# Feed-forward and attention block on eight cores: tiles of 128 rows in place of halves of 256, with the engines' programs written out

### What is the reference?

```python
# x: (8, 512, 128); 16 heads of 8; hidden 352; window of 128 keys back
def _layernorm(x):                      # eps 1e-5
    return (x - mean(x)) / sqrt(var(x) + eps)
def _L0_ffn_ref(x, theta, phi, theta_noise, phi_noise):
    real = x @ cos(theta + theta_noise)
    imag = x @ sin(phi + phi_noise)
    return sqrt(real * real + imag * imag)
def attention(x, wq, wk, wv, wo):
    q, k, v = x @ wq, x @ wk, x @ wv     # 16 heads of 8
    q, k = apply_rope(q), apply_rope(k)
    mask = (j <= i) & (i - j <= 128)
    probs = softmax(where(mask, q k^T * 8 ** -0.5, min))
    return (probs @ v) @ wo
def _L0_attn_ref(x, ...):
    h = x + attention(layernorm(x, ln1_g, ln1_b))
    n = layernorm(h, ln2_g, ln2_b)
    return h + (silu(n @ w1) * (n @ w3)) @ w2
x = x + 0.5 * _L0_ffn_ref(_layernorm(x))
x = x + _L0_attn_ref(_layernorm(x))
x = x + 0.5 * _L0_ffn_ref(_layernorm(x))
```

### What does the change do?

The unit becomes a tile of 128 rows (the front end takes tiles 0, 1, and 2 with 3). Attention has ten steps, five groups of blocks by two head-group pairs, and a group may straddle two tiles. The first tile of x is centred by a matmul with the matrix I - 1/128 and multiplied by the uncentred weights; the other tiles still use centred weights, which the same matrix makes. The angle reduction is shorter, the rotation of tile 1 takes q and k together, the spreading of the values goes from VectorE to ScalarE. The fillers inside the loop and behind it are gone and 22 `keep_warm` stay in the front end. Tiles 1 to 3 pass through the hidden layer behind the last step. The loops are replaced by a written list of calls for each engine. Of ScalarE's list only the end is shown, and the tile versions of helpers are as those of the halves with 128 rows.

```diff
 P = 128
-HALVES = 2
-HALF = SEQ // HALVES
-HT = HALF // P
+TILES = SEQ // P
 QUADS = HEADS // 4
 BQ = 32
 NJ = SEQ // BQ
-HJ = HALF // BQ
+TJ = P // BQ
 WIN = P + BQ
 VC = 4 * (HD + 1)
 CHUNKS = 3
@@ -34,28 +32,28 @@
 THETA = 10000.0
 NEG = -1e30
 UP_FLOOR = -43.0
-GROUPS = (((0, 1, 2, 3), (4, 5), (6, 7)), ((8, 9, 10), (11, 12, 13), (14, 15)))
-STEPS = tuple((hf, a, g) for hf in range(HALVES) for a in range(2) for g in range(3))
+TWO_PI = 2 * float(np.float32(3.1415925))
+UNITS = ((0, 1), (1, 2), (2, 4))
+GROUPS = ((0, 1, 2, 3), (4, 5, 6), (7, 8, 9), (10, 11, 12), (13, 14, 15))
+STEPS = tuple((g, a) for g in range(len(GROUPS)) for a in range(2))
 NS = len(STEPS)
-COLS = dict(g1=0, b1=1, g2=2, b2=3, qmask=4, vmask=8, corner=12)
+SLOT = (0, 4, 0, 4, 0)
+PIECES = (((0, 4, 0),), ((4, 3, 0), (0, 1, 3)), ((1, 2, 0), (4, 2, 2)), ((6, 1, 0), (0, 3, 1)))
+COMPLETE = (2, 6, 8, 10)
+POOL_NORMS, POOL_GATES, POOL_POWERS = 2, 2, 2
 PACK = 5 * P + 12 + 2 * BQ
-PIECES = (slice(0, 2), slice(2, 3))
-SPARE_COLS = 224
-FILL = (5, 5, 3, 3, 3, 3, 3, 3, 3, 0, 3, 3)
-PLACE = dict(
...
-            g.memset(averages[:], 1.0 / P).then_inc(averages_made, 1)
+            g.memset(centre[:], -1.0 / P).then_inc(centre_zeroed, 1)
+            pool.wait_ge(centre_zeroed, 1)
+            g.affine_select(out=centre[:, :], in_=centre[:, :], compare_op=ALU.not_equal, fill=1.0 - 1.0 / P, base=0,
+                            pattern=[[-1, P]], channel_multiplier=1).then_inc(centre_made, 1)
...
+            ones_columns()
             power(1)
-            rope_k(0)
-            y_tiles(0)
-            rope_q(1)
-            rope_k(1)
-            y_tiles(1)
+            power(2)
+            residual_input(0)
+            residual_input(1)
+            norm1(2)
+            residual_input(2)
+            residual_input(3)
+            rope_both()
+            rope_one(0)
+            rope_one(1)
+            residual_sum(0)
             norm2(0)
-            residual_sum(0)
-            gate()
+            gate(0)
             residual_sum(1)
+            power_2(0)
+            norm2(1)
+            residual_sum(2)
+            residual_sum(3)
+            gate(1)
+            power_2(1)
...
+            exp(8, 0)
+            exp(8, 1)
+            o_copy(2)
+            exp(9, 0)
+            exp(9, 1)
+            attn_T(1)
+            turned_x2(0)
             o_copy(3)
-            attn_T(1)
-            turned_x(1, 0)
-            half_rstd(1, 0)
-            h_scale(1)
-            square(1, 0)
+            h_ln(1)
+            square_2(0)
+            h_exp(1)
+            x2_ln(0)
+            x2_exp(0)
+            attn_T(2)
+            mag2_ln(0)
+            attn_T(3)
+            mag2_exp(0)
             normed2T(1)
-            magnitude(1, 0)
+            h_ln(2)
+            h_exp(2)
+            h_ln(3)
+            h_exp(3)
+            normed2T(2)
             sigmoid_exp(1)
+            normed2T(3)
             sigmoid_ln(1)
             sigmoid_out(1)
-            turned_x(1, 1)
-            half_rstd(1, 1)
-            square(1, 1)
-            magnitude(1, 1)
+            sigmoid_exp(2)
+            sigmoid_ln(2)
+            sigmoid_exp(3)
+            sigmoid_out(2)
+            sigmoid_ln(3)
+            sigmoid_out(3)
...
             def angle_weights():
                 dve.wait_ge(angles_in, 16)
                 v.scalar_tensor_tensor(out=ang[:, 0, :], in0=raw[:, 0, :], scalar=math.pi / 2, in1=raw[:, 1, :],
                                        op0=ALU.add, op1=ALU.add)
                 v.tensor_tensor(ang[:, 1, :], raw[:, 2, :], raw[:, 3, :], ALU.add).then_inc(angle_step, 1)
                 dve.wait_ge(angle_step, 1)
                 big = 1.5 * 2 ** 23
-                v.tensor_scalar(turns[:], ang[:], 1 / (2 * math.pi), big, ALU.mult, ALU.add).then_inc(angle_step, 1)
+                v.tensor_scalar(whole[:], ang[:], 1 / (2 * math.pi), big, ALU.mult, ALU.add)
+                v.tensor_scalar(turns[:], ang[:], 1 / (2 * math.pi), None, ALU.mult).then_inc(angle_step, 1)
                 dve.wait_ge(angle_step, 2)
-                v.tensor_scalar(turns[:], turns[:], big, None, ALU.subtract).then_inc(angle_step, 1)
-                dve.wait_ge(angle_step, 3)
-                v.scalar_tensor_tensor(out=ang[:], in0=turns[:], scalar=-6.28125, in1=ang[:],
-                                       op0=ALU.mult, op1=ALU.add).then_inc(angle_step, 1)
-                dve.wait_ge(angle_step, 4)
-                v.scalar_tensor_tensor(out=ang[:], in0=turns[:], scalar=-(2 * math.pi - 6.28125), in1=ang[:],
-                                       op0=ALU.mult, op1=ALU.add).then_inc(angle_step, 1)
-                dve.wait_ge(angle_step, 5)
-                v.tensor_scalar(ang[:], ang[:], float(np.float32(3.1415925)), -float(np.float32(3.1415925)),
-                                ALU.min, ALU.max).then_inc(angles_ready, 1)
...
+                v.scalar_tensor_tensor(out=ang[:], in0=whole[:], scalar=big, in1=turns[:],
+                                       op0=ALU.subtract, op1=ALU.subtract).then_inc(angles_ready, 1)
...
+            def square():
+                dve.wait_ge(spec_mm[0], 1)
+                v.tensor_copy(spectrum[:], SPEC_BANK[0][:, 0:2 * P]).then_inc(sq_dve, 1)
+                dve.wait_ge(sq_dve, 1)
+                v.tensor_tensor(sq[:, 0, 0], spectrum[:], spectrum[:], ALU.mult).then_inc(sq_dve, 1)
+            x_stats_(0)
             angle_weights()
-            x_stats_(0)
+            x_stats_(1)
+            x_stats_(2)
             centred_weights()
-            x_stats_(1)
-            dve.wait_ge(idents_made, 1)
-            v.tensor_copy(ident_r[:], ident[:]).then_inc(ident_r_made, 1)
-            power(0, 0)
-            add_magnitude(0, 0, xt, x1)
+            square()
+            power()
+            x1_(0)
             x1_stats_(0)
+            x1_(1)
+            x1_stats_(1)
             norm1(0)
-            add_magnitude(0, 1, xt, x1)
-            x1_stats_(1)
+            x1_(2)
+            x1_stats_(2)
+            norm1(1)
             rotate(0, 0)
-            rope_q()
+            rope_first(0)
             rotate(0, 1)
-            split_heads((2, 3))
-            norm1(1)
+            rope_first(1)
+            last_heads()
+            rotate_both()
             maximum(0, 0)
             maximum(0, 1)
-            spread_values()
-            for u in range(NS):
-                if u + 1 < NS:
-                    maximum(u + 1, 0)
-                    maximum(u + 1, 1)
-                turn(u, 0)
-                turn(u, 1)
-                if at("rot", u):
-                    rotate(1, 0)
-                    rotate(1, 1)
-                if at("attn", u):
-                    normalise(0)
-                if at("h", u):
-                    residual(0)
-                if at("up", u):
-                    clamp_up(0)
-                    weight_up(0)
+            maximum(1, 0)
+            maximum(1, 1)
+            turn(0, 0)
+            rotate(2, 0)
+            rotate(2, 1)
+            turn(0, 1)
+            turn(1, 0)
+            turn(1, 1)
+            maximum(2, 0)
+            maximum(2, 1)
+            maximum(3, 0)
+            maximum(3, 1)
+            turn(2, 0)
+            turn(2, 1)
+            turn(3, 0)
+            maximum(4, 0)
+            maximum(4, 1)
+            maximum(5, 0)
+            normalise(0)
+            maximum(5, 1)
+            turn(3, 1)
+            turn(4, 0)
+            maximum(6, 0)
+            residual(0)
+            h_stats_(0)
+            maximum(6, 1)
+            turn(4, 1)
+            maximum(7, 0)
+            turn(5, 0)
+            maximum(7, 1)
+            turn(5, 1)
+            turn(6, 0)
+            turn(6, 1)
+            turn(7, 0)
+            clamp_up(0)
+            maximum(8, 0)
+            weight_up(0)
             normalise(1)
+            maximum(8, 1)
+            turn(7, 1)
+            maximum(9, 0)
+            maximum(9, 1)
+            turn(8, 0)
+            turn(8, 1)
+            turn(9, 0)
             sum_x2(0)
+            turn(9, 1)
+            normalise(2)
             residual(1)
-            norm2(1)
-            power(1, 0)
+            h_stats_(1)
+            x2_stats_(0)
+            normalise(3)
+            residual(2)
+            h_stats_(2)
+            residual(3)
+            h_stats_(3)
+            norm2(2)
             clamp_up(1)
+            norm2(3)
+            x3_(0)
             weight_up(1)
-            add_magnitude(1, 0, x2, x3)
-            gate()
+            clamp_up(2)
+            clamp_up(3)
+            weight_up(2)
+            weight_up(3)
             sum_x2(1)
-            power(1, 1)
-            add_magnitude(1, 1, x2, x3)
+            gate(2)
+            x2_stats_(1)
+            gate(3)
+            sum_x2(2)
+            x2_stats_(2)
+            sum_x2(3)
+            x2_stats_(3)
+            x3_(1)
+            power_2(2)
+            power_2(3)
```

(383 more changed lines are left out.)

788 lines of the change are left out of this document (351 added, 437 removed).

### What does the profiler show before the change?

How to read it: one execution, slowest core, us unless ns; L and a number is a source line. 1 busy time by engine, 2 the same in 40 slices (tenths; PEclk the granted TensorE clock), 3 DMA queues, 4 the chain that set the end, 5 groups by cost and what they waited for, 6 DMA issues and landing times.

```text
span 93.4 us, 1988 instructions; the slowest of 8 cores (90.1 to 93.4 us)
## 1 busy us (share of the span) xinstructions
PE 76.3 (82%) x810; PEld 53.5 (57%) x810; DVE 52.5 (56%) x138; ACT 39.6 (42%) x95; POOL 14.2 (15%) x30
## 2 busy tenths in 40 slices
PE   1679896899979999999999699619997988949600
PEld 0135642656765878877788478408787764817300
DVE  0084546693997299566768471852360664684240
ACT  2218585740243166761343060351393157570540
POOL 6004130037000390000000000180008030000000
PEclk9999999999999999999999957997599999999995
DMA  0889300000000000000000000000000000001001
GB/s 2 256 191 296 143 0 0 0 11 0 0 0 0 7 0 0 7 4 0 7 0 0 0 0 7 0 0 0 0 0 7 0 0 0 0 19 37 0 0 56
DMA packets 1672, 2.45 MB, mean 26 GB/s; under 512 B 128, under 2 KB 1152, under 8 KB 1664
## 3 DMA queue, kind: packets, MB, share of 16 engines
q1 hardware_dynamic: 1376, 1.70, 6.2%
q10 hardware_dynamic: 288, 0.63, 2.6%
HBM read 2.07 MB, written 0.26 MB: 25 GB/s over the span
## 4 chain that ended last, share of the span: by engine, by line
PE 68%; ACT 12%; DVE 8%; DMA 5%; issue 2%; POOL 2%; DVEq 0%
PE ps L753 12%; PE ps L785 10%; PE ps L825 6%; PE ps L677 6%; PE ps L765 5%; DMA xt<-x 5%; PE ps L703 5%; PE ps L716 4%; PE ps L672 4%; PE ps L682 4%; PE ps L843 3%; ACT sig L298 3%; PE ps L799 2%; ACT mag L298 2%; PE ps L742 2%
## 5 line engine op out<-in xcount | busy, mean ns | idle before, releaser
L298 ACT ACTIVATE prob<-ps 128x320 f32<-128x320 f32 (+2 forms) x24 | 10.9, 505 | 18.3 <-PE ps L765 18.3
L677 PE MATMUL ps<-ident_b 128*128 128x512 bf16 x51 | 15.1, 429 | 1.9 <-POOL ident_b L232 1.9
L547 DVE TENSOR_REDUCE nmax<-ps 128x2 fp32r<-128x320 f32 (+2 forms) x24 | 12.6, 568 | 4.3 <-PE ps L753 4.1
L560 DVE STREAM_TRANSPOSE prob_T<-prob 128x320 f32<-128x320 f32 (+2 forms) x24 | 12.9, 576 | 2.3 <-ACT prob L298 2.2
L753 PE MATMUL ps<-k_rope,q_heads 32*128 32x160 f32 (+4 forms) x128 | 11.7, 309 | 0.0
L785 PEld LDWEIGHTS ps<-prob_T,v_heads 128*36 128x36 f32 x288 | 9.7, 120 | 2.8 <-issue 2.4
L785 PE MATMUL ps<-prob_T,v_heads 128*36 128x64 f32 (+3 forms) x288 | 11.0, 230 | 0.0
L753 PEld LDWEIGHTS ps<-k_rope,q_heads 32*128 32x128 f32 x128 | 8.9, 187 | 2.2 <-issue 1.7
L677 PEld LDWEIGHTS ps<-ident_b 128*128 128x128 bf16 x51 | 5.3, 107 | 7.0 <-POOL ident_b L232 1.9
L825 PE MATMUL ps<-n2T,late_sb 128*128 128x256 f32 x24 | 7.4, 472 | 1.1 <-ACT n2T L298 1.1
L765 PE MATMUL ps<-nmax,ident_r 128*128 128x320 f32 (+2 forms) x24 | 8.1, 419 | 0.0
(11 more groups left out here) (91 smaller groups left out, 99.9 us busy)
## 6 DMA issues: line engine op xcount, KB each, us to landing
late_sb<-late SPq DMA_DIRECT2D x1, 640.0 KB, 9.5
cos_sin<-tables SPq DMA_DIRECT2D x1, 512.0 KB, 8.4
qkv_sb<-qkv ACTq DMA_DIRECT2D x1, 358.0 KB, 7.0
raw<-angles ACTq DMA_DIRECT2D x1, 256.0 KB, 4.2
xt<-x SPq DMA_DIRECT2D x2, 128.0 KB, 5.8
out<-x SPq DMA_DIRECT2D x2, 128.0 KB, 1.8
```

Of the source, the lines that this page charges most:

```text
L298: return nc.scalar.activation(*a, **k)
L547: v.tensor_reduce(nmax[:, u, b, 0:n], SCORE_BANK[2 * (u % 2) + b][:, 0:n * cols].rearrange("p (j c) -> p j c", c=cols), AX, ALU.max, negat ...
L560: v.transpose(dst, src).then_inc(turned, 1)
L677: mm(bank.rearrange("p (b n) -> p b n", b=4), ident_b[:, :], ident_b[:].unsqueeze(1).to_broadcast([P, 4, P]), start=True, stop=True)
```

### How fast was the old version?

| | before |
|---|---|
| median of 3 runs | 95.11 us |
| the profiled execution, its time | 95.16 us |
| its span, slowest core (all cores) | 93.4 us (90.1 to 93.4) |
| TensorE matmul busy | 76.3 us (82%), 810 instructions |
| VectorE busy | 52.5 us (56%), 138 instructions |
| ScalarE busy | 39.6 us (42%), 95 instructions |
| GpSimd busy | 14.2 us (15%), 30 instructions |
| share of the chain that ended last | TensorE 68%, ScalarE 12%, VectorE 8%, DMA 5% |

### What happened to the run time?

The kernel now needs 17.2% less time.

The kernel takes 78.69 us (median, 78.3 to 79.15), against 95.11 us before: ratio 0.828, 95% interval 0.818 to 0.837. The profiled execution took 79.0 us.

What follows compares the result with a forecast made beforehand. The prediction took TensorE to bound the kernel where the change acts. It summed 13.4 + 7.7 + 38 + 20 = 79 us, plus 1.7 us for measured time and some 4 us for unseen waits: 84.5 us, range 79 to 91.5.

Steps and rivals of the forecast that it cites:

- TensorE bounds the attention steps, not VectorE: Between 23.1 and 71.3 us: TensorE bounds the kernel, busy 25.00 + 18.83 us against VectorE's 19.83 + 11.40 us.
- Fillers, 5 us; waits on the half's chain, 3 to 4 us; hidden layer moved out, 3.3 us: together 12 us: Attention stretch: 41 fillers, waits on half 0's chain and three quarters of the hidden layer go, 48 - 12 = 36 us.
- The two engines will wait for each other, 38 us: Attention stretch: VectorE needs 32 us at best, near TensorE's 36, so mutual waits make it 38 us.
- The front end gives up 2 us: Before the first score: only 128 projected rows needed instead of 256, so the 9.7 us stage loses about 2 us.
- The tail falls from 22.1 to 20 us: Behind attention: three tiles, about 4 us each per engine, one chain about 13 us, others queued; 20 us against 22.1.
- Some 4 us for waits that can't be seen: Whole kernel: some 4 us added because order written by hand leaves waits the forecaster can't see.
- Without fillers the clock falls, 97 us: Attention loop and tail: TensorE pauses, half clock for half of 60 us returns about 14 us; chance of slower 0.07.

### Why was the prediction right in direction and too small?

The kernel went from 95.11 to 78.69 us. The main cause: TensorE's program now always has work for it during the attention steps, and most of the time in the tail. Before, it ran in order into the long chains of a half (output projection, norm, transpose), stood idle, ran fillers, and came out of the longest wait at half clock. On the slowest core the attention steps fell from 49.2 to 36.3 us and the tail from 22.1 to 18.2 us; the front end, 22.0 us before and 22.7 us after, gave nothing. What shows it: with a single chain, tile 0's second norm and hidden layer, waited for again in the new kernel, it took 84.8 us instead of 78.7, by 3.4 us of waiting and 5.5 us at a granted clock of 0.50. With the tail's three tiles kept in step instead of overlapped it took 88.6 us, and 85.7 us with matmuls in its waits that kept the clock at 1.00, so the overlap is worth about 7 us at full clock. These costs are each of one part undone in the new kernel and are not shares of the 16.4 us.

- *TensorE bounds the attention steps, not VectorE.* Right. It is busy 36.3 of 36.3 us. With 41 fillers put back the new kernel lost 4.2 us, nearly their whole pipelined time of 0.10 to 0.12 us each. VectorE was busy some 8 of 10 us. The Trainium skill, "PSUM — Partial Sum Buffer", section "Engine vs sequencer instructions", says that matmuls start and complete in program order. The trace of the kernel before agrees: a transpose that waited 2.05 us kept all later attention matmuls back.
- *Fillers, 5 us; waits on the half's chain, 3 to 4 us; hidden layer moved out, 3.3 us: together 12 us.* Near as a sum, and partly by luck. From the end of the first score, where the forecast began, to the last matmul with values, the slowest core fell from 48.2 to 35.2 us. Taken from the old kernel alone the fillers were worth 1.6 us, since much of their time only filled waits on the exponentials. TensorE stood idle for 4.4 us (48.2 less 43.8 busy), somewhat more than I gave; the chain's 7.1 us of waits and gaps also holds time in which it had other work. The hidden layer's 4.5 us ran mostly at half clock, at 0.62, for which my sum had no term, and of the half's two tiles one stays in the attention steps, a half and not a quarter: its hidden layer takes 1.5 us at full clock. And about 1.4 us of the fall is half clock that six of the eight cores did not have before.
- *The two engines will wait for each other, 38 us.* Missed by 3 us: it was 35.2 us, and no such wait appears on TensorE.
- *The front end gives up 2 us.* Wrong: averaged over the cores the first score came at 21.5 us in both kernels, and on the slowest core 0.7 us later than before. On that core the last part of x landed at 8.64 us, and transposes of it stood in TensorE's and ScalarE's lists ahead of the sine, whose angles were ready at 6.17 us. Moved behind it, they gave 1.4 us back.
- *The tail falls from 22.1 to 20 us.* It fell to 18.2 us. The work per tile was near my 4 us on each engine (for the three tiles TensorE was busy 12.2, ScalarE 13.8 and VectorE 11.0 us), but I had one tile's chain of 13 us with the others queued behind it; they overlap better.
- *Some 4 us for waits that can't be seen.* This is the step that failed. The sum without it was 79 + 1.7 = 80.7 us, 2 us from the measured 78.7; the allowance rested on no row, made it 84.5 us, and put the lower bound at 79.0 us, just above the result. In place of 4 us the runs showed one wait that the written order brought, that of the sine in the front end, worth 1.4 us; TensorE had no wait in the attention steps, and the tail came out 1.8 us below its forecast. The order was there to be read, and placed each chain between independent attention matmuls. That the sum itself was so near is luck in part: the front end was forecast 2.7 us too short, the attention steps 2.8 us and the tail 1.8 us too long.
- *Without fillers the clock falls, 97 us.* It did not: the granted clock is 1.00 from 22.7 to 59 us, where TensorE is busy throughout without fillers. The Trainium skill, "TensorE: Matmul & The Clock Gate", section "What's actually happening", has it that "the default state is throttled, and activity releases the throttle". The runs agree: 1.00 in the dense attention steps, 0.50 for 5.5 us behind the wait of 3.4 us, and 1.00 in a staged tail whose waits hold matmuls, against 0.50 to 0.62 without them.

Not run apart: ten steps in place of twelve. In the chains, scores and weighing fell together by 0.8 us (20.3 to 19.5), and 0.8 us is what twenty-eight matmuls with the values lost to the lower clock in the old kernel (1.77 against 0.98 us), so it seems to be little. The shorter angle reduction and the other changes to the front end were not run apart either; together they gave nothing there.

### What carries over to other kernels?

Where an in-order TensorE is the bound, look at what stands behind each of its waits: put a dependent chain's matmuls among independent ones, and split the work into tiles small enough for that. Price a wait of some 3 us twice, as itself and as the half clock behind it: here 3.4 us of waiting cost 6.3 us. If a forecast rests on an order that is written out, read it through instead of adding an allowance, and test each list for an early entry that waits on a late transfer. Look at all cores before a difference between two slowest cores is put down to the change: here cores of one execution differed by 2.5 us in the front end.

### What did the runs show of the hardware?

A wait of 3.4 us cost 6.3 us, since 5.5 us of solid work behind it were granted 0.50. Even a short wait can be followed by half clock, and not on every core: a wait of 0.91 us came on all eight cores of the kernel before, and on the slowest alone the stretch from 50 to 60 us, in which it falls, was granted 0.83 and not 0.98 or more. Why this core alone is open. Full clock on all eight cores needs no fillers when matmuls with data are dense: each core of the new kernel shows 1.00 from 22 to 60 us. And the same transfer, the last part of each core's x, landed at different times: it was used at 6.89 us on core 1 and at 8.69 us on core 5 of one execution.
